# The order of the eight matmuls of a turn, between the lower and the upper half of the partitions

**Trace summary.** One profiled execution on the slowest core, in us unless ns is written; L12 is line 12 of the kernel. 1 busy time (PEld: TensorE's weight loads), 2 busy tenths in 40 slices (PEclk: granted clock), 3 DMA queues, 4 the chain that ended last, 5 costly groups with the idle time before them and its releaser, 6 DMA issues.

```text
span 914.2 us, 17548 instructions
## 1 busy us (share of the span) xinstructions
PE 887.2 (97%) x7996; PEld 281.4 (31%) x7996; DVE 516.8 (57%) x877; ACT 45.2 (5%) x103; POOL 0.2 (0%) x4
## 2 busy tenths in 40 slices
PE   7998799899999999999999999999999999999996
PEld 4332233223333333333323333233333233333331
DVE  2100331645457664775659857588855978763553
ACT  2100101000100010000100010000010000010111
POOL 0000000000000000000000000000000000000000
PEclk9999999999999999999999999999999999999999
DMA  9999999999999998999899997999979999999995
GB/s 382 421 420 422 420 419 420 422 420 420 420 391 423 421 399 331 421 420 422 359 415 405 386 406 267 421 410 391 389 284 390 420 409 387 399 421 419 420 423 207
DMA packets 50619, 362.09 MB, mean 396 GB/s; under 512 B 5616, under 2 KB 5744, under 8 KB 6768
## 3 DMA queue, kind: packets, MB, share of 16 engines
q1 hardware_dynamic: 49392, 358.86, 95.8%
q10 hardware_dynamic: 1152, 2.10, 0.6%
HBM read 358.84 MB, written 2.10 MB: 395 GB/s over the span
## 4 chain that ended last, share of the span: by engine, by line
PE 85%; DMA 13%; DVE 1%; issue 1%; ACT 0%; DVEq 0%
PE banks_ps L439 81%; DMA slots<-adj_chunks 13%; PE banks_ps L430 3%; PE banks_ps L509 1%; PE banks_ps L503 1%; DMA work<-params 0%; DVE work L782 0%; DVE work L774 0%; DVE g L797 0%; ACT agg_sb L610 0%; PE banks_ps L415 0%; PE banks_ps L409 0%; DVE work L668 0%; DVE work L672 0%; DVE sums L792 0%
## 5 line engine op out<-in xcount | busy, mean ns | idle before, releaser
L439 PE MATMUL banks_ps<-slots,yz 128*32 128x512 f32 x5952 | 707.9, 594 | 14.2 <-DMA slots<-adj_chunks 9.8
L439 PEld LDWEIGHTS banks_ps<-slots,yz 128*32 128x32 f32 x5952 | 205.4, 110 | 423.1 <-issue 391.2
L439 PE MATMUL banks_ps<-slots,mixes 128*32 128x512 f32 x1792 | 253.0, 594 | 0.0
L709 DVE TENSOR_TENSOR slots<-slots 128x1024 f32<-128x1024 f32 x56 | 68.5, 1224 | 106.9 <-PE banks_ps L439 106.7
L439 PEld LDWEIGHTS banks_ps<-slots,mixes 128*32 128x32 f32 x1792 | 71.3, 110 | 169.0 <-issue 163.6
L727 DVE TENSOR_TENSOR agg_sb<-agg_sb,banks_ps 32x512 f32<-32x512 f32 x56 | 38.4, 686 | 60.3 <-ACT held L601 58.8
L714 DVE TENSOR_TENSOR slots<-slots 128x1024 f32<-128x1024 f32 x56 | 68.6, 1226 | 1.9
L712 DVE TENSOR_TENSOR slots<-slots 128x1024 f32<-128x1024 f32 x56 | 68.6, 1226 | 1.9
L710 DVE TENSOR_TENSOR slots<-slots 128x1024 f32<-128x1024 f32 x56 | 68.2, 1219 | 0.0
L743 DVE TENSOR_TENSOR g<-banks_ps,g 128x512 f32<-128x512 f32 x8 | 5.5, 692 | 96.9 <-PE banks_ps L509 96.9
L727 DVE TENSOR_TENSOR held<-held,banks_ps 32x512 f32<-32x512 f32 x56 | 38.3, 684 | 1.8
(11 more groups left out here) (64 smaller groups left out, 168.1 us busy)
## 6 DMA issues: line engine op xcount, KB each, us to landing
slots<-adj_chunks SPq DMA_DIRECT2D x340, 1024.0 KB, 11.5
slots<-xT_parts SPq DMA_DIRECT2D x2, 1024.0 KB, 5.9
out<-g ACTq DMA_DIRECT2D x8, 256.0 KB, 7.2
work<-params SPq DMA_DIRECT2D x1, 224.0 KB, 2.5
```

The source lines that it names most:

```text
L439: return pe.matmul(banks_ps[quarter(q), bank, :], stationary, moving, start=first, stop=last)
L709: v.tensor_tensor(a22, a21, a22, ALU.add).then_inc(quads_summed, 1)
```

**Timings so far.**

| what | value |
|---|---|
| time, median of 3 runs | 915.81 us (915.55 to 916.41) |
| profiled execution: its time, and its span in the profile | 915.97 us, 914.2 us |
| TensorE matmuls (PE) busy | 887.2 us, 97% of the span |
| weight loads (PEld) busy | 281.4 us, 31% |
| VectorE (DVE) busy | 516.8 us, 57% |
| ScalarE (ACT) busy | 45.2 us, 5% |
| queue of the loads, share of 16 DMA engines | 95.8%, 358.86 MB |
| mean granted TensorE clock | 0.994 |
| chain that ended last, shares | PE 85%, DMA 13%, DVE 1%, issue 1% |
| starts of first-layer turns in that chain | 260.23, 346.13, 450.90, 561.75, 684.61, 826.35 us |

**Task.**

```python
agg = adj @ x                                  # layer 1: 8192x8192 by 8192x64
x = layernorm(x + agg @ weight)
a = adj + eye(n)                               # layer 2
deg = a.sum(axis=1)
dinv = where(deg > 0, deg ** -0.5, 0)
a_norm = dinv[:, None] * a * dinv[None, :]
x = layernorm(x + (a_norm @ x) @ W)
```

**Modification.** The loops over the halves (`a`) and over the four column groups (`q`) trade places, so that the eight matmuls use the halves 0, 1, 0, 1 and so on. The two increments of the semaphore, one behind each half, become one increment by two behind the last matmul.

```diff
-                for a in range(2):
-                    for q in range(HT):
+                for q in range(HT):
+                    for a in range(2):
                         mm = pe.matmul(tiles_ps[:, a * HT + q, :],
                                        agg_sb[half(a), q * P:(q + 1) * P], from_agg[half(a), :],
                                        start=True, stop=True)
-                    mm.then_inc(halves_turned, 1)
+                mm.then_inc(halves_turned, 2)
```

**After the run.** The kernel needs nearly the same time, 0.3% less.

The changed kernel takes 913.04 us (median of 7 runs, 912.46 to 913.74) against 915.81 us (915.55 to 916.52): a ratio of 0.997 with a 95% interval of 0.996 to 0.998, or 2.77 us less. Its profiled execution took 913.16 us, with a span of 911.4 us.

The account below looks back on a forecast made before the run. The prediction took TensorE to bound the kernel where the change acts. Five turns from 260 to 685 us, each 0.72 us shorter, save 3.6 us from 915.8 us, giving 912.2 us, range 910.5 to 915.6.

Parts of the forecast that it names:

- TensorE bounds the kernel where those five turns lie: From 188 us to the last waits, TensorE's matmuls form an unbroken chain, with five 1.64 us first-layer turns from 260 to 685 us.
- Row halves overlap as column quarters do: In a turn, matmuls and weight loads of different row halves overlap, as large products in column quarters do: 3535 us within 707.9.
- A turn would fall to 0.92 us and save 0.72 us: Each first-layer turn's sixteen records need about eight slots of 0.103 us plus one more, 0.92 us instead of 1.64.
- The staggered start: In each changed turn, one further slot of 0.103 us beyond the eight for the overlapped records.
- today four in a row use the same half: In the old turn, four successive matmuls use one half of the array; each of sixteen records takes 0.103 us of the chain.
- The first two turns and the one at 826 us don't count: Loads set the pace before 188 us and a load wait hides the turn at 826 us, so these three save nothing.
- transfers without a gap: After about 800 us transfers run at 419 to 423 GB/s; the chain ends with a 28.99 us load wait.
- VectorE loses nothing: At the five turns, VectorE waits for the whole turn in either order, so no early half is lost.
- The rival, that each change of half drains the array,: Halves don't overlap; drains of some 0.06 us, seven per turn, add 2.5 us over six turns: 918.3 us; chance of slower 0.08.

**Why the prediction was right, and where its sum was off.**

The main cause of the 2.77 us: the matmuls of a turn's two halves run at the same time when they stand next to each other, which shortens each turn from 1.64 to 1.09 us, and the five turns from 260 to 685 us lie on the path that sets the end: 5 x 0.55 = 2.75 us. With all eight matmuls in the lower half, in the same alternation of banks, a turn took 1.98 us and the kernel 917.57 us. With the changed order in those five turns alone the kernel took 913.38 us, in the other three alone 915.86 us, and in the old order with the two semaphore increments made one 916.12 us, against 915.80 us before.

- **TensorE bounds the kernel where those five turns lie.** Right. From 188 us to the last load, the chain is TensorE's in both kernels, and what a turn lost, everything behind it gained: the turn at 826 us begins 2.80 us earlier than before.
- **Row halves overlap as column quarters do.** Right. Two loads and two matmuls begin together at 260.10 and 260.11 us. The Trainium skill, in the page "TensorEngine Tiling (Array Packing)", section "Tiling Modes", says that different tiles of the array can load weights and multiply in parallel. The trace agrees: a turn took 1.09 us, against 1.98 us with all sixteen records in one half.
- **A turn would fall to 0.92 us and save 0.72 us.** This step was mis-sized; the saving was 0.55 us. It read 1.64/16 = 0.103 us as the cost of a record with nothing overlapping. In the traces a record costs 0.111 us, and about 0.20 us of a turn lie beyond its records, at 16 records in a row as at 8 pairs: the new turn is 8 x 0.111 + 0.20 = 1.09. The old turn wasn't free of overlap: its upper half began 0.55 us after its lower half, beside the fifth of eight records, and 0.55 + 1.09 = 1.64. So the saving is that late start. The staggered start, counted as one more record's time, was 0.007 us. With 0.55 in place of 0.72 the sum gives 913.1 us; 912.2 was forecast and 913.04 measured.
- **"today four in a row use the same half", and so nothing overlaps yet.** This was the false premise behind that size. Near 260.72 us, in the old order, two records begin within 0.02 us, and one has the 373 ns of a half's first; the lower half's last record begins only at 261.05 us. The Trainium skill, in the page "TensorE: Matmul & The Clock Gate", section "Part 3: Packing small matmuls — row/col tiling", says that matmuls start and end strictly in the order of the program. By that rule the upper half could begin no earlier than the lower half's last record, 0.88 us into the turn, and the old turn would take 0.88 + 1.09 = 1.97 us; the trace disagrees, with a start 0.55 us into the turn and 1.64 us.
- **The first two turns and the one at 826 us don't count.** Right: the changed order in those three alone gave 915.86 us. The reason given for the last, transfers without a gap, holds only just. From 830 us on TensorE waited for loads 0.2 us before the change, 0.5 us with only the increments made one, and 0.7 us with the three turns changed: its own work and the last load arrive almost together. Had the turns become longer, the last would have counted, as it did with all matmuls in the lower half.
- **VectorE loses nothing.** Right. Its waits for these turns fell from 96.9 to 92.6 us in all, 8 x 0.54 us.
- **The rival, that each change of half drains the array,** did not happen: a turn with seven changes of half took 1.09 us, as eight steps of 0.111 us and the 0.20 us that a turn without any change of half has too. Its price of 0.06 us came from no row.

**What to carry to other kernels.**

Where matmuls use only half of the partitions, put those of the two halves next to each other; here that saved 0.55 of 1.64 us a turn for an exchange of two loops. The two halves wrote to different banks here, and whether that is needed wasn't tried. Before taking half of a stretch as the gain, look inside it in the timeline for what already overlaps, and for the part that doesn't shrink with the number of records. Then count only the places where the engine's time reaches the end of the kernel: here five of eight.

**What the runs showed of the hardware.**

- TensorE did not keep to the order of the program between the two halves: with four matmuls of the lower half in front of four of the upper, the upper half began 0.55 us into the turn, 0.33 us before the lower half's last record began. The turn with no overlap at all took 1.98 us, this one 1.64 us. Within a half the records started one by one, 0.111 us apart.
- About 0.20 us of a turn lie beyond its records, in the changed order as with all matmuls in one half. Some 0.1 us of it stands behind the first record of a half, in the middle of the old turn too, where the shape of the matmuls doesn't change; the rest stands between the last record and the 128-row by 32-column products that follow. The Trainium skill, in the page "TensorEngine Tiling (Array Packing)", section "Tiling Modes", says that a change of the tiling drains TensorE. No run here shows that the 0.20 us come from that: half of it is seen without a change of the tiling, and where the tiling changes, TensorE also meets a semaphore.
